# A token router's indirect scatters: from a bounds check to destinations that need none

**Profile.** How to read it: one execution, slowest core, us unless ns; L and a number is a source line. 1 busy time by engine, 2 the same in 40 slices (tenths; PEclk the granted TensorE clock), 3 DMA queues, 4 the chain that set the end, 5 groups by cost and what they waited for, 6 DMA issues and landing times.

```text
span 370.9 us, 5276 instructions
## 1 busy us (share of the span) xinstructions
PE 263.0 (71%) x1624; PEld 176.9 (48%) x1624; DVE 232.0 (63%) x641; ACT 146.8 (40%) x270; POOL 226.6 (61%) x229
## 2 busy tenths in 40 slices
PE   8679695959688795936000899999989999930281
PEld 6566574637474664526000455555545555510270
DVE  4878889696979788855300127767747776780081
ACT  2463534426162543213000257667655766720000
POOL 0100877777777777777677045777777878777200
PEclk9785788796978888875555799999998999995587
DMA  6999020200920000000000489895000000000498
GB/s 164 418 405 397 25 84 26 80 28 26 210 51 14 14 16 16 14 14 15 12 14 14 61 125 138 132 152 89 19 20 27 21 27 22 27 25 24 175 376 361
DMA packets 60138, 35.94 MB, mean 97 GB/s; under 512 B 50203, under 2 KB 52828, under 8 KB 60114
## 3 DMA queue, kind: packets, MB, share of 16 engines
q1 hardware_dynamic: 50674, 25.45, 26.3%
q0 software_dynamic: 7104, 5.87, 5.4%
q10 hardware_dynamic: 2336, 4.33, 3.0%
HBM read 15.98 MB, written 21.20 MB: 100 GB/s over the span
## 4 chain that ended last, share of the span: by engine, by line
DVE 26%; PE 21%; ACT 19%; POOL 14%; issue 11%; DMA 5%; POOLq 1%; SPq 1%; ACTq 0%; DVEq 0%
PE psD L1125 10%; ACT hid L616 9%; POOL slot_rows L464 8%; POOL token_out L497 6%; PE psD L1057 6%; DVE squares L714 5%; ACT yT L626 4%; DMA x_all<-token_out 3%; DVE rows L811 2%; DVE mix L837 2%; DVE mix L832 2%; ACT sq L583 2%; DMA pix<-in_x_dram 1%; DVE x L843 1%; ACT logvar L535 1%
## 5 line engine op out<-in xcount | busy, mean ns | idle before, releaser
L464 POOL DMA_INDIRECT slot_rows<-rows,slots x128 | 127.0, 992 | 60.2 <-issue 38.6
L497 POOL DMA_INDIRECT token_out<-ys_all,meta_all x94 | 97.5, 1037 | 43.9 <-issue 25.9
L907 DVE TENSOR_TENSOR ys_all<-psD,meta_all 128x256 f32<-128x256 f32 (+1 forms) x41 | 17.1, 418 | 66.8 <-PE psD L1135 34.7
L1125 PE MATMUL psD<-hid,w_all 128*64 128x256 f32 (+1 forms) x328 | 44.2, 391 | 6.3 <-ACT hid L616 1.9
L960 PE MATMUL psX<-ident_b 128*128 128x512 bf16 x68 | 27.4, 581 | 27.7 <-POOL pool_mark L472 27.7
L626 ACT ACTIVATE yT<-psD,b_cols 128x256 f32<-128x256 f32 (+1 forms) x41 | 19.2, 469 | 41.1 <-PE psD L1125 41.1
L714 DVE TENSOR_REDUCE squares<-sq 128x16 f32<-128x1024 f32 x16 | 19.5, 1216 | 22.8 <-ACT sq L583 22.1
L1057 PE MATMUL psD<-kc,x1T 128*128 128x128 f32 x128 | 26.5, 391 | 9.0 <-ACT x1T L576 9.0
L1125 PEld LDWEIGHTS psD<-hid,w_all 128*64 128x64 f32 x328 | 20.1, 138 | 22.1 <-ACT hid L616 13.8
L1057 PEld LDWEIGHTS psD<-kc,x1T 128*128 128x128 f32 x128 | 24.9, 300 | 11.0 <-ACT x1T L576 7.0
L960 PEld LDWEIGHTS psX<-ident_b 128*128 128x128 bf16 x68 | 8.7, 137 | 43.1 <-POOL pool_mark L472 27.8
(11 more groups left out here) (166 smaller groups left out, 499.9 us busy)
## 6 DMA issues: line engine op xcount, KB each, us to landing
slot_rows<-x_all SPq DMA_DIRECT2D x8, 660.0 KB, 8.0
x_all<-slot_rows SPq DMA_DIRECT2D x39, 128.0 KB, 2.8
x_in<-in_x_dram SPq DMA_DIRECT2D x8, 512.0 KB, 4.1
token_out<-zero_row SPq DMA_DIRECT2D x8, 512.0 KB, 10.9
slot_rows<-rows,slots POOLq DMA_INDIRECT x128
x_all<-token_out SPq DMA_DIRECT2D x4, 512.0 KB, 8.7
w_all<-in_L_ffn_w_dram SPq DMA_DIRECT2D x3, 512.0 KB
token_out<-ys_all,meta_all POOLq DMA_INDIRECT x94, 2.2
```

The costliest lines, as they stand in the source:

```text
L464: pool.indirect_dma_start(out=slot_rows, out_offset=bass.IndirectOffsetOnAxis(ap=slots[G.u][:, s:s + 1], axis=0), in_=rows[G.u][:, s, :], ...
L497: pool.indirect_dma_start(out=token_out, out_offset=bass.IndirectOffsetOnAxis(ap=ids[:, i, 1:2], axis=0), in_=ys[b][:, i, :], in_offset=No ...
L907: nc.vector.tensor_tensor(ys[b][:, 0:count, :], psD[:, 512 * w + 2 * P:512 * w + 2 * P + count * C].rearrange("p (i c) -> p i c", c=C), me ...
L1125: last = nc.tensor.matmul(psD[a * C:(a + 1) * C, 512 * w:512 * w + tiles // 2 * P], w2_all[:, e, half, :], hid[w][:, half, a, 0:tiles // 2 ...
```

**Old kernel.**

| | us |
|---|---|
| median of three runs | 375.23 |
| the profiled execution, its time | 373.84 |
| its span, from first to last instruction | 370.9 |
| PE busy | 263.0 |
| DVE busy | 232.0 |
| POOL busy | 226.6 |
| ACT busy | 146.8 |
| mean granted clock of TensorE | 0.814 |

**Computes.**

```python
T, C = B * L, ceil(1.25 * T / E)                  # 16384 tokens, E = 8, capacity C = 2560
logits = x @ gate_w + gate_b                      # x: the layer-normed tokens
idx = argmax(softmax(logits)); prb = its probability
pos = (cumsum(one_hot, axis=0) * one_hot).sum(-1) - 1
kept = pos < C
buf = zeros((E, C, D)).at[idx, where(kept, pos, C)].set(x, mode='drop')
hmid = relu(einsum('ecd,edf->ecf', buf, w1) + b1)
ybuf = einsum('ecf,efd->ecd', hmid, w2) + b2
y = ybuf[idx, minimum(pos, C - 1)] * (prb * kept)
y = nan_to_num(y, nan=0, posinf=1e4, neginf=-1e4)
out = tokens + y
```

**Change tried.** Nothing is dropped any more; every index of a scatter names a row that exists.

- `slot_rows` has 16384 rows for each expert in place of 2560, so that rank 2561 and above have a row too. Only the first 2560 of each expert are initialised and read. `over` and its instruction (L864) are gone; the other two make `slot_f` and `slots`, the second now waiting for the first.
- `token_out` has 8 x 2560 more rows behind the 16384. The empty row's token number is set by an IOTA on POOL to 16384 + its place in the expert, which SP now awaits before L378. `own_rows` on the DVE adds, in each of the 41 units, the expert's 2560 x e to the numbers that are 16384 or more, so that each empty slot has a row of its own.
- Both indirect DMAs lose `bounds_check` and `oob_is_err`, and POOL loses the two registers.

```diff
-    slot_rows = nc.dram_tensor("slot_rows", (SLOTS, ROW), fp32, kind="Internal").ap()
-    token_out = nc.dram_tensor("token_out", (NTOK, C), fp32, kind="Internal").ap()
+    slot_rows = nc.dram_tensor("slot_rows", (E * NTOK, ROW), fp32, kind="Internal").ap()
+    token_out = nc.dram_tensor("token_out", (NTOK + E * CAP, C), fp32, kind="Internal").ap()
...
-            sp.wait_ge(empty_set, 2)
+            sp.wait_ge(empty_set, 3)
             for e in range(E):
-                sp.dma_start(slot_rows[e * CAP:(e + 1) * CAP, :].rearrange("(p j) c -> p j c", p=P),
+                sp.dma_start(slot_rows[e * NTOK:e * NTOK + CAP, :].rearrange("(p j) c -> p j c", p=P),
                              empty_row).then_inc(slot_init, 16)
...
             nc.gpsimd.iota(token_i[:], pattern=[[1, S]], base=0, channel_multiplier=S).then_inc(token_counted, 1)
+            pool.wait_ge(empty_set, 2)
+            nc.gpsimd.iota(empty_row[:, :, C + 1].bitcast(i32), pattern=[[1, ST]], base=NTOK,
+                           channel_multiplier=ST).then_inc(empty_set, 1)
...
                     pool.indirect_dma_start(
                         out=slot_rows, out_offset=bass.IndirectOffsetOnAxis(ap=slots[G.u][:, s:s + 1], axis=0),
-                        in_=rows[G.u][:, s, :], in_offset=None,
-                        bounds_check=last_slot, oob_is_err=False).then_inc(rows_out[G.u], 16)
+                        in_=rows[G.u][:, s, :], in_offset=None).then_inc(rows_out[G.u], 16)
...
                         pool.indirect_dma_start(
                             out=token_out, out_offset=bass.IndirectOffsetOnAxis(ap=ids[:, i, 1:2], axis=0),
-                            in_=ys[b][:, i, :], in_offset=None,
-                            bounds_check=last_token, oob_is_err=False).then_inc(y_out[b], 16)
+                            in_=ys[b][:, i, :], in_offset=None).then_inc(y_out[b], 16)
...
-                    st.done(nc.vector.scalar_tensor_tensor(slot_f[:], pick[:], float(CAP), rank[:], ALU.mult, ALU.add))
-                    st.wait(st.done(nc.vector.tensor_scalar(over[:], rank[:], float(CAP), float(1 << 20),
-                                                            ALU.is_gt, ALU.mult)))
-                    nc.vector.scalar_tensor_tensor(slots[u][:], slot_f[:], float(E * CAP - 1), over[:], ALU.add,
-                                                   ALU.add).then_inc(slots_done, 1)
+                    st.wait(st.done(nc.vector.scalar_tensor_tensor(slot_f[:], pick[:], float(NTOK), rank[:],
+                                                                   ALU.mult, ALU.add)))
+                    nc.vector.tensor_scalar(slots[u][:], slot_f[:], float(E * NTOK - 1), None,
+                                            ALU.add).then_inc(slots_done, 1)
...
+            def own_rows(n, st):
+
+                e, at, count = UNITS[n]
+                ids, to = meta_all[:, e, at:at + count, 1], empties[:, 0:count]
+                st.wait(st.done(nc.vector.tensor_scalar(to, ids.bitcast(i32), float(NTOK), float(e * CAP),
+                                                        ALU.is_ge, ALU.mult)))
+                st.wait(st.done(nc.vector.tensor_tensor(ids.bitcast(u32), ids.bitcast(i32), to, ALU.add)))
+
...
                 scaled(n, st)
+                own_rows(n, st)
                 guard(n, st)
```

More of the change, by code:

```diff
@@ L30 @@
 CAP = -(-NTOK * 5 // (4 * E))
-SLOTS = E * CAP
 ROW = C + 2
@@ L170, in build @@
         slot_f = sb("slot_f", [P, S])
-        over = sb("over", [P, S])
         token_f = sb("token_f", [P, S])
@@ L184, in build @@
         edge = sb("edge", [P, UT, C])
+        empties = sb("empties", [P, UT])
         edge_free = sb("edge_free", [P, 1])
@@ L297, in build @@
         FIRST_STEPS = 8
-        TURN_STEPS = 25
-        LAST_STEPS = 18
+        TURN_STEPS = 24
+        LAST_STEPS = 17
         SET_STEPS = 4
@@ L408, in load_slots @@
                 e, at, tiles = UNITS[n]
-                here = slot_rows[e * CAP + at * P:e * CAP + (at + tiles) * P, :].rearrange("(i p) c -> p i c", p=P)
+                here = slot_rows[e * NTOK + at * P:e * NTOK + (at + tiles) * P, :].rearrange("(i p) c -> p i c", p=P)
                 sp.dma_start(x_all[:, e, at:at + tiles, :], here[:, :, 0:C]).then_inc(slot_loaded[e], 16)
@@ L448, in start @@
                 pool.sem_inc(work, 1)
-            last_slot = pool.alloc_register("last_slot")
-            pool.reg_mov(last_slot, SLOTS - 1)
-            last_token = pool.alloc_register("last_token")
-            pool.reg_mov(last_token, NTOK - 1)
             def dispatch(T):
@@ L928, in _ @@
             for n in range(len(UNITS)):
-                st = Steps(A_STEPS + 2 * n)
+                st = Steps(A_STEPS + 4 * n)
                 scaled(n, st)
+                own_rows(n, st)
                 guard(n, st)
```

**Forecast.** POOL's time per scatter was taken to bound the send stage and nearly bound dispatch. Gains 3.8 + 9.0 less 0.4 and 0.9 made 11.5 us; 373.84 - 11.5 + 1.39 gave 363.7 us, range 354 to 378.

**Effect.** Faster: a run takes 1.2% less time than it did.

The changed kernel takes 370.48 us (median of four runs, 369.01 to 371.94) against 375.99 of the kernel before (four runs, 375.05 to 377.43). The medians differ by 5.5 us; the ratio that was measured, which is not simply the quotient of the medians, is 0.9877, with a 95% interval of 0.9834 to 0.992, so 1.2% faster. Ratios in this document leave out the few executions that fell into the chip's slower state. A repetition beside other runs gave 0.9878 (0.9828 to 0.9929). The forecast was 363.7, so the direction was right and the gain half or less of the 11.5 us I had worked out: 5.5 us by the medians, 4.6 us by the ratio. The range, 354 to 378, holds the time.

What follows compares the result with a forecast made beforehand.

Steps and rivals of the forecast that it cites:

- Step 1: Both scatters on POOL: the bound check costs x = 0.10 us of each scatter's 0.98, bounded between 0 and 0.84.
- step 3: Send stage: 90 scatters each cheaper by 0.10 us gain 9.0 us, counting in full while POOL stays behind the front.
- step 2: Dispatch: POOL catches up and waits for the last slots, which come 0.6 us earlier; gain 3.8 us.
- The signs that I had named: Changed profile: scatter means 0.88 on L461 and 0.94 on L493, POOL idle before each dispatch group, mark at 200.5.
- Step 4: `own_rows` on the DVE: 0.42 us a unit, within its idle 0.71, leaving 0.29; first units delayed, 0.4 us lost.
- Step 5: Send stage: the two `own_rows` instructions hold up POOL's scatters through the port shared with the DVE; 0.9 us lost.
- rival B: Send stage: `own_rows` makes the DVE hold the shared port more often, adding 5.6 us; 381 with a free check; chance 0.15.
- Step 6: Costs nothing: the IOTA on POOL is hidden, initialisations keep their bytes, 1.6 MB more written is not waited on.
- A: Both scatters: the check is free or made anyway, period stays 1.28, time 376.1 us; chance 0.27.
- C: Both scatters: the check costs 0.16 to 0.3 us, the front becomes the bound, time 356 to 354 us; chance 0.22.

Runs made afterwards that it cites:

- the padded front: One 128x128 matmul more in each unit from the fourth, added to the kernel before (ratio 0.995) and to the changed kernel (0.9841).
- the dispatch-only trace: The kernel before with only the larger slot table, no `over` and no bound on the dispatch scatter: 0.9971.
- the first two experiments: The changed kernel with bounds put back on both scatters: 0.9973; the kernel before with `own_rows` added, bounds and tables as before: 0.9986.

**Why the prediction was half right.**

*What bounds the kernel.* Right: POOL's time per scatter bounds the send stage, and POOL and the DVE are matched in dispatch. Three scatters less gave 3 us, and with the guard gone the stretch is 90 scatters at their own pace.

*Step 1, the price x.* This is the step that failed. I reasoned from 7.6 ns a row to a tenth of it for the comparison and took 0.10 us. It is 0.009 (0.80 us on 90 scatters without the guard, 0.92 with the padded front). The 9.0 of step 3 and all 3.8 of step 2, which needs POOL to catch up with the DVE, rested on it, and little of that was there. The lower end of the bound, drawn from rows that show the same 0.98 whether a row is dropped or not, was nearly the truth, and I should have stayed nearer to it: an instruction whose duration does not react to what the check decides gave no reason for a tenth. That the direction came true, and the time fell within the range, was in part luck: at the true price my own steps give 0.8 + 1.2 - 0.4 - 0.9 = 0.7 us of gain, too little to measure, and what made the rest was in no step. The signs that I had named said it too: the mean scatter was 0.989 on L461 and 1.004 on L493 (forecast 0.88 and 0.94), POOL waited for slots before the first two groups only, and the mark fell at 204.49 and not at 200.5.

*Step 2, dispatch, 3.8 expected, nothing measured in the first pair of traces.* With x = 0.009, 112 scatters save 1.0 us and POOL's lag of 2.6, of which 0.95 was its start behind the first slots, is not used up: POOL does not come to wait for the slots, and an earlier slot is worth nothing. In this pair the saved time did not arrive either, as the turns alternated and the DVE's slots came later: the last at 180.54.

```profile
179.92 0.38 DVE L856 TENSOR_REDUCE rank<-own 128x16 f32<-128x128 f32 x1
180.34 0.17 DVE L858 SCALAR_TENSOR_TENSOR slot_f<-pick,rank 128x16 f32<-128x16 f32 x1
180.54 0.17 DVE L860 TENSOR_SCALAR slots<-slot_f 128x16 uint32<-128x16 f32 x1
```

The 0.20 from L858 to L860 is as forecast. Where the turns are even the shorter turn shows too: a settled turn takes 20.52 to 20.55 us before and 20.45 to 20.47 in the dispatch-only trace, 0.07 against the 0.08 I took, and from the first slots to the last it is 143.42 in place of 143.82. It is not seen in the time, because POOL stays behind.

*Step 3, 9.0 expected for the send stage.* By x it should have been 0.8; 3.1 and 3.9 were measured. The term had the wrong cause. The traces have seven and two long scatters in place of 16, and nine or fourteen times 0.25 us are 2.3 and 3.5: that and the 0.8 make up the gain.

*Steps 4 and 5.* Step 4 was right in its sizes: 0.17 for each instruction, and where the front keeps its 2.82 the DVE is idle for up to 0.31 in place of 0.71. Between units 22 and 30 it does not keep it, as shown above. The 0.4 for the first units cannot be told from the spread between executions. Step 5 had the right mechanism, the DVE's instructions on SBUF operands against the scatters, and the wrong account of it. I took the excess to grow with the DVE's work, 0.9 us more; it fell, from 5.5 us to 3.1 (94 x 0.033). It depends on how the two periods stand to each other, and I had the numbers: every second scatter long, a pair at 2.82 and a unit at 2.82. I also read too much into those rows: 16 of the 90 scatters are long, 15 of them in two such rows, and not every second one of the stretch, as rival B has it too. (B's 23 x 0.25 is 5.75, not 5.6; that changes nothing.)

*Step 6.* Right as far as the traces show. The larger traffic is there (7.42 MB on the scatter queue, before) and costs nothing that can be told.

```profile
q0 software_dynamic: 7104, 7.42, 6.3%
```

*The rivals.* A's premise, that the check is nearly free, was right, and its time, 376.1, wrong, because in the send stage the price of the check by itself is not the price of its presence. The rule of the Trainium skill that I set beside it ("DMA: Bandwidth & Descriptors", section "Anatomy of one DMA": descriptor generation is small) fits the 9 ns, though it says nothing of a check, and it does not fit the stage as a whole, which the 0.98 us that POOL spends on each scatter bound. B fell with the first two experiments, which have `own_rows` and the bounds: 0.9973 and 0.9986. C, the front as the bound, is far off: unit 38 is finished on the DVE at 327.48 and POOL sends its first tile at 338.33, so 10.9 of the 12.0 us of backlog are left, and POOL still shows no gap above 0.31 after unit 2.

*Open.* Why a hold-up is 0.25 us, and why the bounded scatter of another trace is 983 ns and the unbounded 967 (the medians lie from 975 to 983 and from 967 to 971), was not tried. Nor was the changed kernel without `own_rows`: scatters that nothing orders would then write the same rows of `token_out`. That the resonance explains all that is left of the 1% between the changed kernel and the one with its bounds back is not shown: a trace is of one execution, and the padded pair differs by as much in time without a lock.

**What to carry to other kernels.**

Where two engines that share a port run periodic work, compare the periods, hold-up included: a row of equally long instructions at equal distances in the timeline is a sign of a lock, and here 9 ns on one side, or an instruction added off the bound, broke it. When an instruction's duration does not depend on what an option decides, take the option's price near zero until a trace shows it. And where POOL's scatters bound a stage, fewer of them can be worth as much as cheaper ones: three of 94 gave 3.1 us of the stretch, as much as the whole change (3.1 us).

**What the runs showed of the hardware.**

An indirect scatter of 128 rows occupies POOL for 975 to 983 ns with a bound and 967 to 971 without one (medians of fourteen traces, both scatters), and the next follows after 0.30 us in either case. Dropping rows does not make the bounded one shorter: the dispatch scatter takes 977 or 978 ns where rows are dropped and 975 where the bound lies at the end of the larger table and none is.

A scatter that starts while the DVE's L907 or L901 runs, which reads one operand from PSUM and one from SBUF, is not held up: none of the 153 such scatters in the traces took more than 0.98 us. One that starts during a guard instruction can be: by 0.03 to 0.15 us at most places, and by 0.25 us where it starts 0.04 to 0.06 us after the start of `COPY_PREDICATED`.

Not expected: dispatch turns come in two patterns. Two turns of the kernel before and two of the changed one, by windows (us, then busy us and instructions of PE, PEld, DVE, ACT, POOL, then the granted clock):

```profile
96.94:117.46 20.52, 16.14 (x95) 11.63 (x94) 16.91 (x40) 8.59 (x13) 15.64 (x17) 0.83 0.43 75
117.46:137.99 20.53, 16.11 (x95) 11.60 (x94) 16.96 (x40) 8.54 (x13) 15.65 (x17) 0.83 0.06 14
```

```profile
99.01:118.42 19.41, 14.76 (x107) 11.01 (x106) 16.62 (x40) 8.86 (x13) 14.84 (x15) 1.00 0.40 78
118.42:140.19 21.77, 17.32 (x83) 12.71 (x81) 16.48 (x39) 8.36 (x12) 16.61 (x17) 0.69 0.08 26
```

Either every settled turn takes 20.5 us at a mean clock of 0.83, or they alternate between 19.4 at 1.00 (2.4 GHz throughout) and 21.8 at 0.69 (more than half of it at 1.2 GHz); in three of the six only the first turns do. The even pattern is in eight of the fourteen traces, the alternating one in six, in kernels whose dispatch is the same as well as in changed ones. Where they alternate the mark came at 204.5 to 208.0, where they do not at 203.6 to 204.9. What decides between them is open; it may be part of why runs of one kernel differ by 2 to 4 us, which no run here shows.
